# Later W1 turning in the head, and x0's shifts copied by DMA instead of selected by matmuls, in a DLRM tower kernel

**Profiler page.** The page is one execution under the profiler, slowest core; times in us unless marked ns, Lnnn a source line. Parts: engine busy times, 40 slices in busy tenths (PEclk is TensorE's granted clock), DMA queues, the critical chain, the costliest instruction groups (busy, mean ns, idle before and its releaser), DMA issues.

```text
span 837.1 us, 12159 instructions
## 1 busy us (share of the span) xinstructions
PE 726.7 (87%) x3432; PEld 516.3 (62%) x3432; DVE 648.5 (77%) x1665; ACT 431.4 (52%) x1403; POOL 222.9 (27%) x247
## 2 busy tenths in 40 slices
PE   3007989998989999898989889999989999999977
PEld 0003656676657777676656667766656687766757
DVE  0015899999979677898979766998969876999960
ACT  1002565666656445566646444755646554766741
POOL 6740051603350312503350220613270000110100
PEclk9999999999999999999989999999999999999989
DMA  6500000000000000000000000000000000000000
GB/s 192 188 11 2 2 3 2 5 1 3 3 5 1 3 3 2 4 1 4 4 4 2 2 5 1 5 2 2 2 7 2 1 1 1 0 1 1 1 1 0
DMA packets 7819, 9.96 MB, mean 12 GB/s; under 512 B 3915, under 2 KB 6715, under 8 KB 7366
## 3 DMA queue, kind: packets, MB, share of 16 engines
q1 hardware_dynamic: 2630, 7.86, 2.6%
q0 software_dynamic: 5120, 1.29, 1.8%
HBM read 9.13 MB, written 0.00 MB: 11 GB/s over the span
## 4 chain that ended last, share of the span: by engine, by line
PE 61%; DVE 21%; issue 11%; another core or an unknown queue 3%; ACT 2%; DMA 1%; DVEq 0%; SPq 0%; ACTq 0%
PE x_ps L673 10%; DVE sums L564 10%; PE v_ps L648 7%; PE v_ps L650 6%; PE v_ps L649 6%; PE a_ps L650 5%; PE a_ps L648 5%; PE a_ps L649 5%; PE s_ps L699 5%; PE s_ps L780 3%; PE pair_ps L757 2%; DVE scaled L502 2%; DVE z_sb L538 2%; DVE sums L510 2%
## 5 line engine op out<-in xcount | busy, mean ns | idle before, releaser
L441 ACT ACTIVATE scaled<-a_ps,x0c 128x128 f32<-128x128 f32 x1216 | 348.1, 369 | 300.6 <-PE a_ps L650 268.9
L564 DVE SCALAR_TENSOR_TENSOR sums<-v_ps,x0c,sums 128x128 f32<-128x128 f32 x1024 | 287.0, 342 | 75.7 <-PE v_ps L650 63.6
L648 PE MATMUL v_ps<-w_hi,x_hi 128*128 128x512 f32 x320 | 191.7, 599 | 15.9 <-DVE sums L564 12.4
L317 POOL DMA_INDIRECT e_sb<-in_tables,ids_now x140 | 149.8, 1070 | 40.7 <-issue 38.9
L333 POOL TENSOR_TENSOR diag_sb<-x0c,eye_sb 128x320 f32<-128x320 f32 x64 | 50.2, 788 | 400.1 <-PE s_ps L780 399.7
L673 PE MATMUL x_ps<-z_sb,w_sb 117*128 117x512 f32 (+1 forms) x210 | 112.7, 618 | 22.3 <-DVE z_sb L538 11.8
L649 PE MATMUL v_ps<-w_lo,x_hi 128*128 128x512 f32 x320 | 128.9, 403 | 0.3 <-issue 0.3
L650 PE MATMUL v_ps<-w_hi,x_lo 128*128 128x512 f32 x320 | 128.2, 401 | 0.0
L648 PE MATMUL a_ps<-w_hi,x_hi 128*128 128x512 f32 (+1 forms) x320 | 125.0, 390 | 0.5 <-issue 0.4
L649 PE MATMUL a_ps<-w_lo,x_hi 128*128 128x512 f32 (+1 forms) x320 | 124.2, 388 | 0.0
L650 PE MATMUL a_ps<-w_hi,x_lo 128*128 128x512 f32 (+1 forms) x320 | 124.0, 388 | 0.0
(11 more groups left out here) (78 smaller groups left out, 648.8 us busy)
## 6 DMA issues: line engine op xcount, KB each, us to landing
w_sb<-in_w SPq DMA_DIRECT2D x1, 2496.0 KB
e_sb<-in_tables,ids_now POOLq DMA_INDIRECT x140
s_sb<-in_w SPq DMA_DIRECT2D x2, 1024.0 KB, 6.4
wt_sb<-in_wt SPq DMA_DIRECT2D x1, 768.0 KB
s_sb<-in_w SPq DMA_DIRECT2D x1, 512.0 KB
wt_sb<-in_wt SPq DMA_DIRECT2D x1, 512.0 KB
w_raw<-in_w0a SPq DMA_DIRECT2D x1, 409.5 KB
w_raw<-in_w0b SPq DMA_DIRECT2D x1, 409.5 KB
```

The source lines that it names most:

```text
L317: pool.indirect_dma_start(out=e_sb[0:rows, i, :], out_offset=None, in_=tables, in_offset=bass.IndirectOffsetOnAxis(ap=ids_now[0:rows, 0, i ...
L441: last = nc.scalar.activation(scaled[:, s % 2, i, j, :], a_ps[n % 2][:, j * MAPS:(j + 1) * MAPS], ACT.Copy, scale=x0c[:, k % 4, s, lo + j: ...
L564: nc.vector.scalar_tensor_tensor(out=sums[:, s % 2, j, :], in0=v_ps[n % 2][:, j * MAPS:(j + 1) * MAPS], scalar=x0c[:, k % 4, s, lo + j:lo ...
L648: nc.tensor.matmul(to, high, w_high, start=True, stop=False)
```

**Old kernel.**

| what | value |
|---|---|
| time, median of 3 runs | 837.4 us (835.33 to 839.29) |
| the profiled execution's own time | 839.0 us |
| its span | 837.1 us |
| PE busy | 726.7 us (87%) |
| DVE busy | 648.5 us (77%) |
| ACT busy | 431.4 us (52%) |
| POOL busy | 222.9 us (27%) |
| mean granted TensorE clock | 0.976 |
| DMA load of 1024 KB, issue to landing | 6.4 us |
| DMA load of 5 or 10 KB, issue to landing | 1.6 us |

**Reference program.**

```
e = stack([tbl_f[ids[:, f]] for f in range(39)], axis=1)      # x0: (512, 39, 16)
for W in (f0, f1, f2):                                        # (39*39,128), (128*39,128), (128*39,128)
    z   = einsum('bfd,bgd->bfgd', x0, xk).reshape(b, f*g, d)
    xk  = einsum('bpd,pm->bmd', z, W)
    outs.append(xk)
z = sum over d of concat(outs, axis=1)                        # (512, 384)
h = relu(concat([z, dense_ctx]) @ W_top1 + b_top1)
h = relu(h @ W_top2 + b_top2)
y = h @ W_top3
```

**Modification.** The W1 loads are issued after the first gathers have landed. The first W1 piece is turned inside the first chunk's layer 1, the other two after it; the order of the 32x32 matmuls in a piece goes over the row groups first. In chunks 1 to 15, SyncE copies rows of `a_sb` at an offset into one of four buffers `b_sb`, 20 DMAs of 39 rows of 2 KB for a chunk, and VectorE multiplies that by `a_sb`; the select matmuls of `pair_ps` for these chunks are gone. Products and layer 1 matmuls keep their half steps. The first chunk keeps its select matmuls.

```
-PAIR_AT = (0, 2, 4, 6, 8, 10, 12)
-Z0_AT = tuple(h + 1 for h in PAIR_AT)
-X1_AT = tuple(h + 2 for h in PAIR_AT)
+SHIFT_BUFS = 4
+Z0_AT = (1, 3, 5, 7, 9, 11, 13)
+X1_AT = tuple(h + 1 for h in Z0_AT)
...
+        b_sb = sb("b_sb", [3 * F0, SHIFT_BUFS, COLS])
...   SyncE
-            for p, (lo, hi) in enumerate(W1_PIECES):
-                sp.dma_start(s_sb[:, GG * lo:GG * hi, :], w1[:, GG * lo:GG * hi, :]).then_inc(w1_in[p], 16)
             sp.dma_start(w0_raw[:, 0, :, :], w0a).then_inc(w0_in, 16)
...
+            sp.wait_ge(first_in[0], 16 * FQ)
+            for p, (lo, hi) in enumerate(W1_PIECES):
+                sp.dma_start(s_sb[:, GG * lo:GG * hi, :], w1[:, GG * lo:GG * hi, :]).then_inc(w1_in[p], 16)
...
+            def slot(t, k):
+                if k < 0 or not exists(t, k + 1):
+                    return
+                for q, rows in enumerate(T0_ROWS):
+                    n = T0 * k + q
+                    if q == 0:
+                        sp.wait_ge(a_ready, 4 * t + k + 2)
+                    if q >= SHIFT_BUFS:
+                        sp.wait_ge(z0_ready, T0 * 4 * t + n + T0 - SHIFT_BUFS + 1)
+                    for s in range(rows // F0):
+                        at = 3 * q + s
+                        sp.dma_start(b_sb[F0 * s:F0 * (s + 1), n % SHIFT_BUFS, :],
+                                     a_sb[at:at + F0, :]).then_inc(b_in[n % SHIFT_BUFS], 16)
...   ScalarE
-            round_w1(0)
-            round_w1(1)
             turn_out(0)
...
-            slots(act, slot, lambda: round_w1(2))
+            slots(act, slot, lambda: round_w1(0), rest_of_w1)     # rest_of_w1: pieces 1 and 2
...   VectorE
-            low_w1(0)
-            low_w1(1)
             dve.wait_ge(pads_ready, 4)
             split_first(0)
...
-                        dve.wait_ge(pair_done, n0 + 1)
+                        dve.wait_ge(b_in[buf], 16 * SHIFTS_IN_BLOCK * t + 16 * shifts_in(n))
...
-                        nc.vector.tensor_tensor(z0_sb[0:rows, q % 2, :], pair_ps[0:rows, :], a_sb[0:rows, :],
+                        nc.vector.tensor_tensor(z0_sb[0:rows, q % 2, :], b_sb[0:rows, buf, :], a_sb[0:rows, :],
...   (first_pairs: low_w1(0) ahead of split_first(1); pieces 1 and 2 after the first slot)
...   TensorE, turn_w1
-                for r in range(4):
-                    if p > 0:
-                        pe.wait_ge(w1_lo_ready, 4 * (p - 1) + r + 1)
-                    rows = slice(32 * r, 32 * r + 32)
-                    for j in range(GG):
+                for n in range(GG):
+                    for r in range(4):
+                        if p > 0 and n == 0:
+                            pe.wait_ge(w1_lo_ready, 4 * (p - 1) + r + 1)
+                        j, rows = (r + n) % GG, slice(32 * r, 32 * r + 32)
                         mm = nc.tensor.matmul(w1_banks[r][32 * j:32 * j + 32, 0:(hi - lo) * MAPS]
...
-            turn_w1(0)
-            turn_w1(1)
             turn_first(0)
...
-                        if isinstance(t, int) and t == 0 and k == 0 and s == 0:
-                            piece = [p for p, (lo, hi) in enumerate(W1_PIECES) if 2 * i + 2 <= hi][0]
-                            pe.wait_ge(w1_lo_ready, 4 * piece + 4)
+                        if isinstance(t, int) and t == 0 and n == 0:
+                            pe.wait_ge(w1_lo_ready, 4 * len(W1_PIECES))
...
-                    if h in PAIR_AT and k != -1 and exists(t, k + 1):
-                        q = PAIR_AT.index(h)
-                        rows = T0_ROWS[q]
-                        if q == 0:
-                            pe.wait_ge(a_ready, 4 * t + k + 2)
-                        else:
-                            pe.wait_ge(z0_ready, T0 * 4 * t + T0 * (k + 1) + q)
-                        nc.tensor.matmul(pair_ps[0:rows, :],
-                                         sel_sb[:, SEL_B + 3 * F0 * q:SEL_B + 3 * F0 * q + rows],
-                                         x0t[:, (k + 1) % 4, :], start=True, stop=True).then_inc(pair_done, 1)
...   (first_pairs, loop over the seven layer 1 steps)
+                    if i == T0 - 3:
+                        turn_w1(0)
+            def rest_of_w1():
+                turn_w1(1)
                 turn_w1(2)
```

More of the change, by code:

```diff
@@ L79, in mac_count, with shifts_in @@
     return MACS * tile + (1 if i == 0 else 1 + 4 * (i - 1) + j + 1)
+def shifts_in(n):
+    return sum(T0_ROWS[m % T0] // F0 for m in range(n % SHIFT_BUFS, n + 1, SHIFT_BUFS))
+SHIFTS_IN_BLOCK = PER_BT * SHIFTS // SHIFT_BUFS
 def group_before(tile, i, back):
@@ L187, in dlrm_tower @@
         pair_done = sem("pair_done")
+        b_in = [sem(f"b_in{b}") for b in range(SHIFT_BUFS)]
         z0_ready = sem("z0_ready")
@@ L223, in exists, with slots @@
             return not isinstance(t, int) or 0 <= 4 * t + k < CHUNKS
-        def slots(eng, one, first=None):
+        def slots(eng, one, first=None, second=None):
             one(0, -2)
@@ L229, in slots @@
                 first()
-            for k in range(-1, PER_BT + 1):
+            one(0, -1)
+            if second:
+                second()
+            for k in range(PER_BT + 1):
                 one(0, k)
@@ L274, in _ @@
             sp.dma_start(dense_sb[:, :], dense_t).then_inc(late_in, 16)
+            def slot(t, k):
[11 more added lines that the diff above has]
+                                     a_sb[at:at + F0, :]).then_inc(b_in[n % SHIFT_BUFS], 16)
+            slots(sp, slot)
             sp.wait_ge(y_ready, B // BT)
@@ L444, in slot @@
                         last.then_inc(scaled_ready, 1)
-            slots(act, slot, lambda: round_w1(2))
+            def rest_of_w1():
+                round_w1(1)
+                round_w1(2)
+            slots(act, slot, lambda: round_w1(0), rest_of_w1)
         @block.vector
@@ L534, in slot @@
                         n0 = T0 * 4 * t + T0 * (k + 1) + q
-                        dve.wait_ge(pair_done, n0 + 1)
+                        n = T0 * k + q
+                        buf = n % SHIFT_BUFS
+                        dve.wait_ge(b_in[buf], 16 * SHIFTS_IN_BLOCK * t + 16 * shifts_in(n))
                         dve.wait_ge(x1_step, n0 - 1)
-                        nc.vector.tensor_tensor(z0_sb[0:rows, q % 2, :], pair_ps[0:rows, :], a_sb[0:rows, :],
+                        nc.vector.tensor_tensor(z0_sb[0:rows, q % 2, :], b_sb[0:rows, buf, :], a_sb[0:rows, :],
                                                 ALU.mult).then_inc(z0_ready, 1)
@@ L587, in first_pairs, with rest_of_w1 @@
                                             a_sb[0:rows, :], ALU.mult).then_inc(z0_ready, 1)
+                low_w1(0)
                 split_first(1)
+            def rest_of_w1():
+                low_w1(1)
                 low_w1(2)
-            slots(dve, slot, first_pairs)
+            slots(dve, slot, first_pairs, rest_of_w1)
         @block.tensor
@@ L624, in turn_w1 @@
                                               start=True, stop=True)
-                    mm.then_inc(w1_turned, 1)
-            turn_w1(0)
-            turn_w1(1)
+                        if n == GG - 1:
+                            mm.then_inc(w1_turned, 1)
             turn_first(0)
@@ L802, in first_pairs, with rest_of_w1 @@
                                      start=(i == 0), stop=(i == T0 - 1)).then_inc(x1_step, 1)
+                    if i == T0 - 3:
+                        turn_w1(0)
+            def rest_of_w1():
+                turn_w1(1)
                 turn_w1(2)
-            slots(pe, slot, first_pairs)
+            slots(pe, slot, first_pairs, rest_of_w1)
 def constants():
```

**Effect.** The kernel now needs 1.5% more time.

The changed kernel takes 851.3 us (median of 9 runs, 847.22 to 853.53) where the kernel before takes 837.93 us (median of 10 runs). The ratio is 1.0149, 95% interval [1.0123, 1.0175]: 1.5% slower. The profiled execution took 851.56 us with a span of 849.7 us; its mean granted TensorE clock was 0.962, against 0.976 before. Ratios and their intervals are computed from undisturbed runs and not from the two medians, so they can differ from the medians' quotient by a few tenths of a per cent.

What follows compares the result with a forecast made beforehand. The prediction took the head to be bound by waiting for W1, and the chunks by TensorE and VectorE, both close to their limit. It summed 837 - 30 - 12 + 3 = 798 us, range 780 to 820 us.

Steps and rivals of the forecast that it cites:

- 12 - 3 = 9 us: Chunks: 12 us saved by dropping 105 select matmuls, less 3 us for stalls on the first product's DMAs.
- The head's 30 us: Head: x0 chain starts about 44 us earlier, first W1 group near 50 us, about 30 us saved.
- the extra W1 work: Head: turning two more W1 pieces follows or interrupts the x0 chain, 10 to 14 us if long waits stay away.
- The price of the wait for the first copies: Chunk starts: first product waits for three DMAs after `a_sb`; under 1 us in each of 15 chunks, 2 to 4 us.
- the cover: Chunk starts: the second bank partly covers the stall of under 1 us in each of 15 chunks.
- TensorE's freed time: Chunks: 105 select matmuls at 0.23 us free 24 us; VectorE has only 12% idle, so half counts, 12 us.
- The other side: Head: W1 turning still takes about 50 us; chunks: 2 us VectorE stalls; near 850 us; slower had chance 0.06.

**Why the prediction was wrong.**

It forecast 798 us, with 780 to 820 us as its range, and a chance of 0.06 for slower; the kernel took 851.3 us, 1.5% more than before.

The main cause of the longer time is the first layer 1 product of each chunk. It now waits for three DMA copies that can only be issued when `a_sb` (x0 three times, the source of the shifts) is written. That product is VectorE's next instruction, so VectorE stands still meanwhile, and TensorE behind it. With the shifts by DMA alone (the old head kept) the kernel took 848.97 us, ratio 1.0115 [1.0061, 1.0168]; with only the first of the seven steps given back to a select matmul, and 17 of the 20 copies kept, the ratio was 0.9966 [0.9917, 1.0015]. The smaller part of the loss is the new head: alone it gave 1.0078 [1.0035, 1.0120].

Of the 53 us by which the forecast missed, the head is the larger part: 30 us were to be saved, and alone it lost 0.78%, about 6.5 us. In the chunks 12 - 3 = 9 us were to be saved, and the copies alone lost 1.15%, about 10 us.

- **The head's 30 us failed at one step: that an earlier x0 chain would run at its old speed.** The chain did start 44 us earlier (VectorE's split of the first embeddings at 17.77 us for 62.17), and the extra W1 work took about what was forecast: from the copy of x0 to the first W1 group 27.7 us, after 16.9 us before, so 10.8 us for 10 to 14. But the 64 small turns of x0 on TensorE, which take 0.72 us when nothing disturbs them (the second 32 samples, at 77.92 us), were not through until 60.5 us: after the first 40, TensorE started one instruction in 0.70 or 1.40 us. With the second 20 gathers held back until after layer 1 this crawl ended at 32.2 us and x0 was copied at 32.61 us; with the last weight loads held back x0 was still copied at 59.62 us. So GpSimd's gathers slow the turns. In the kernel before, W1's turns went into that stretch; with x0's there instead, x0 was ready only 3.8 us earlier, and W1's work came on top. The first group came at 88.33 us for 81.29. The waits of up to 18.30 us for turned W1 in the kernel before had been read as the price of W1; most likely they were the same crawl. They end at the same time (59.57 us), and with that same head, in the profiled execution of the kernel with one select given back, the W1 waits ended already at 40.16 us, x0's turns began at 42.83 us, and these were then not through until 60 us. The kernel before itself was not run with other gathers.
- **The price of the wait for the first copies was mis-sized: nothing covered it.** Forecast were three issues and a landing, some 3 us, against a product that came 2.64 us after the `a_sb` copy; a stall of under 1 us in each of 15 chunks, partly covered by the second bank, 2 to 4 us in all. The stall came about as forecast, though its parts did not: with the shifts by DMA alone VectorE waited 13.4 us for copies, 0.9 us a chunk on average. The issue was priced at 0.45 us from loads from DRAM at the start of the program, and a copy took 0.79 us of the queue (seven in 5.50 us), so that the product came 4.05 us after `a_sb` in the median; the 2.64 us were one early boundary, where the median of before was 3.56. What failed is the cover: without copies and selects the kernel took 830.6 us, so the copies cost 16 to 18 us, all of the stall and more. In the profiled executions of these two kernels TensorE was idle 11.7 us longer with the copies (132.9 after 121.2), and its wait for VectorE's products grew by 11.4 us (27.6 after 16.2). The granted clock was the same in both, 0.968 and 0.967, so a lower clock does not explain it. The Trainium skill, page "DMA: Bandwidth & Descriptors", section "Issuing engines are not separate DMA queues", has it that the time a sequencer takes to start a DMA is usually small beside the DMA itself. This case's trace does not agree for 78 KB copies: three times 0.79 us is over half of the 4.05 us.
- **TensorE's freed time was mis-sized, in the right direction.** Half of 24 us was forecast, from an estimate of 0.23 us for each of the 105 select matmuls, which no run shows. With neither selects nor copies the ratio was 0.9920 [0.9884, 0.9955], 6 to 7 us. TensorE was then busy 15.7 us less (0.15 us a select) and idle 10.8 us more: where it had run a select, it waited in part for VectorE, whose work stayed the same (648 us).
- **The other side was named, and that its time came true is in part luck.** It had it that the long waits have a cause that the later place keeps, so that turning W1 still takes about 50 us after the x0 chain, and that the copies stall VectorE by 2 us a chunk; that would end near 850 us. A cause that stayed was right, but the waits fell on x0's turns and ran beside the gathers, and W1's work took 10.8 us more and not 50; the stalls were 0.6 us a chunk in the changed kernel (8.9 us in all). The chance of 0.06 for slower was far too low: nothing in the profile had explained the waits, which it marked as "remote" and "issue", and the whole gain of the head rested on their going away.

**What to carry to other kernels.**

A long wait whose releaser the profile cannot name is no gain to be had by moving the work that shows it: first find what else runs while it lasts, or move that, and see whether the wait moves with it. Work moved from an engine to a DMA queue costs its longer latency wherever the data are fresh: keep the first use after a fresh result on the short path (here one select matmul) and give only the later ones to the DMA queue. Here that took the loss away; a gain was not shown. Do not count on a spare bank to cover a stall that no row shows covered. And price a DMA issue from a DMA of its own form.

**What the runs showed of the hardware.**

- While GpSimd issues indirect gathers back to back, one each 1.25 us, TensorE's 32x32 turns are held up. In the changed kernel, after the first 40, only one instruction started in 0.70 or 1.40 us; in the five profiled executions with x0's turns beside the gathers, x0's copy came 3.7 to 6.4 us after the end of the last gather. Holding the gathers back moved that with them, both ways. Which resource the two share was not found, nor whether it is the start of the turns or their completion that is held (with the last weight loads held back the last turn is recorded at 29.97 us, x0's copy at 59.62 us). It does not hit all matmuls: in the chunks of the kernel before, 16 turns of 64x64 took 0.44 us at 386.80 us, with gathers at 385.60 and 386.88 us, though these are not as dense as in the head.
- A copy of 39 rows of 2 KB within SBUF held SyncE's queue for 0.79 us, against 0.47 us from one load to the next in the program's first 3 us.
